# A graph attention network's node stage: the self part on ScalarE, the sum of two parts on VectorE

### What does this kernel compute?

```python
m = jax.nn.leaky_relu(x_l[src] + x_r[dst], negative_slope=0.2)
alpha = jnp.einsum('ehc,hc->eh', m, att)
amax = jax.lax.stop_gradient(jax.ops.segment_max(alpha, dst, num_segments=n))
ea = jnp.exp(alpha - amax[dst])
denom = jax.ops.segment_sum(ea, dst, num_segments=n)
w = ea / jnp.maximum(denom[dst], 1e-16)
out = jax.ops.segment_sum(w[:, :, None] * x_l[src], dst, num_segments=n)
out = out.reshape(n, H * C) + bias
return jax.nn.elu(out) + x
```

### Which lines change?

The self part moves from VectorE to ScalarE, as eight activations of 64 columns, one for each head, with the head's weight as scale. The sum of the two parts is a VectorE instruction into a buffer of its own, `oc`, in place of a transfer that GpSimd issued. The rings of `ta` and `ts` shrink from 5 and 4 buffers to 3 each. The elu's readers wait for the sum's semaphore and read `oc`.

```diff
...
         rd = sb("rd", [P, 4, H], F32, pc)
-        ta = sb("ta", [P, 5, D], F32, pc)
-        ts = sb("ts", [P, 4, D], F32, pc)
+        ta = sb("ta", [P, 3, D], F32, pc)
+        ts = sb("ts", [P, 3, D], F32, pc)
+        oc = sb("oc", [P, 3, D], F32, pc)
         mi = sb("mi", [P, 2, D], F32, pc)
...
         gs = sb("gs", [P, 6, D], F32, pc)
-        c_ld, c_ll, c_le, c_sx, c_sg, c_o = (
-            sems("c_" + n, k) for n, k in (("ld", 4), ("ll", 4), ("le", 12), ("sx", 12), ("sg", 6), ("o", 5)))
-        (c_mn, c_df, c_f, c_s, c_den, c_rd, c_w, c_ta, c_ts, c_ex, c_xq, c_x1, c_nm, c_sq, c_ve, c_rs,
+        c_ld, c_ll, c_le, c_sx, c_sg = (sems("c_" + n, k) for n, k in (("ld", 4), ("ll", 4), ("le", 12), ("sx", 12), ("sg", 6)))
+        (c_mn, c_df, c_f, c_s, c_den, c_rd, c_w, c_ta, c_ts, c_o, c_ex, c_xq, c_x1, c_nm, c_sq, c_ve, c_rs,
          c_tr1, c_x1T, c_up, c_hb, c_m8, c_i8, c_ix, c_oh, c_hm, c_trh, c_hT, c_dn, c_x2, c_nm2, c_sq2, c_ve2, c_rs2,
          c_sc, c_gs, c_b2) = (
-            sem("c_" + n) for n in ("mn df f s den rd w ta ts ex xq x1 nm sq ve rs tr1 x1T up hb m8 i8 ix oh hm "
+            sem("c_" + n) for n in ("mn df f s den rd w ta ts o ex xq x1 nm sq ve rs tr1 x1T up hb m8 i8 ix oh hm "
                                     "trh hT dn x2 nm2 sq2 ve2 rs2 sc gs b2").split())
...
         pairwise, fourwise = at_end(2), at_end(4)
-
-        def summed(t):
-
-            return c_o[t % 5], 16 * (t // 5 + 1)

...

-                def average(t):
-                    pool.wait_ge(c_ta, t + 1)
-                    pool.wait_ge(c_ts, t + 1)
-                    pool.dma_start(ta[:, t % 5, :], ts[:, t % 4, :], accum_op=ALU.add).then_inc(c_o[t % 5], 16)
-
                 def minus_mean1(p):
...

-                tiles_in_turn(NT, ((3, average), (9, pairwise(root1)), (6, pairwise(minus_mean1)), (15, fourwise(minus_mean2)),
+                tiles_in_turn(NT, ((9, pairwise(root1)), (6, pairwise(minus_mean1)), (15, fourwise(minus_mean2)),
                                     (20, fourwise(root2)), (1, later_rows)))
...
                     dve.wait_ge(c_w, b + 1)
-                    if t >= 5:
-                        dve.wait_ge(c_ex, t - 4)
-                        dve.wait_ge(c_xq, t - 4)
-                    nc.vector.tensor_tensor(heads(ta[:, t % 5, :]), heads(ai[:, t % 12, 0:XE], CE)[:, :, 0:C],
+                    if t >= 3:
+                        dve.wait_ge(c_o, t - 2)
+                    nc.vector.tensor_tensor(heads(ta[:, t % 3, :]), heads(ai[:, t % 12, 0:XE], CE)[:, :, 0:C],
                                             fe[:, b % 2, 0, s, :].unsqueeze(2).to_broadcast([P, H, C]), ALU.mult)\
...

-                def self_part(t):
-                    s, b = t % 4, t // 4
-                    dve.wait_ge(c_ll[s], 16 * (t // 4 + 1))
-                    if t >= 4:
-                        dve.wait_ge(*summed(t - 4))
-                    nc.vector.tensor_tensor(heads(ts[:, t % 4, :]), heads(li[:, s, :]),
-                                            fe[:, b % 2, 1, s, :].unsqueeze(2).to_broadcast([P, H, C]), ALU.mult)\
-                        .then_inc(c_ts, 1)
+                def average(t):
+                    dve.wait_ge(c_ta, t + 1)
+                    dve.wait_ge(c_ts, t + 1)
+                    if t >= 3:
+                        dve.wait_ge(c_ex, t - 2)
+                        dve.wait_ge(c_xq, t - 2)
+                    nc.vector.tensor_tensor(oc[:, t % 3, :], ta[:, t % 3, :], ts[:, t % 3, :], ALU.add).then_inc(c_o, 1)

                 def positive(t):
-                    dve.wait_ge(*summed(t))
+                    dve.wait_ge(c_o, t + 1)
                     dve.wait_ge(c_ld[t % 4], 16 * (t // 4 + 1))
...
                         dve.wait_ge(c_x1, t - 1)
-                    nc.vector.scalar_tensor_tensor(xq[:, t % 2, :], ta[:, t % 5, :], 0.0, xx[:, t % 4, :],
+                    nc.vector.scalar_tensor_tensor(xq[:, t % 2, :], oc[:, t % 3, :], 0.0, xx[:, t % 4, :],
                                                    ALU.max, ALU.add).then_inc(c_xq, 1)
...
                     (11, hidden), (5, negative), (0, once(larger, 0)), (21, fourwise(slopes)), (11, best), (2, listed_part),
-                    (0, once(below, 0)), (21, fourwise(shifts)), (11, its_number), (2, self_part),
+                    (0, once(below, 0)), (21, fourwise(shifts)), (11, its_number), (3, average),
                     (0, once(edge_share, 1)), (21, fourwise(shifts_up)), (11, number_f), (4, positive),
...

+                def self_part(t):
+                    s, b = t % 4, t // 4
+                    act.wait_ge(c_w, b + 1)
+                    act.wait_ge(c_ll[s], 16 * (t // 4 + 1))
+                    if t >= 3:
+                        act.wait_ge(c_o, t - 2)
+                    for h in range(H - 1):
+                        act.activation(heads(ts[:, t % 3, :])[:, h, :], heads(li[:, s, :])[:, h, :], ACT.Copy,
+                                       scale=fe[:, b % 2, 1, s, h:h + 1])
+                    act.activation(heads(ts[:, t % 3, :])[:, H - 1, :], heads(li[:, s, :])[:, H - 1, :], ACT.Copy,
+                                   scale=fe[:, b % 2, 1, s, H - 1:H]).then_inc(c_ts, 1)
+
                 def exp_of(t):
-                    act.wait_ge(*summed(t))
+                    act.wait_ge(c_o, t + 1)
                     if t >= 2:
                         act.wait_ge(c_x1, t - 1)
-                    act.activation(mi[:, t % 2, :], ta[:, t % 5, :], ACT.Exp).then_inc(c_ex, 1)
+                    act.activation(mi[:, t % 2, :], oc[:, t % 3, :], ACT.Exp).then_inc(c_ex, 1)

...

-                tiles_in_turn(NT, ((4, exp_of), (8, spread1), (0, exp_group), (12, copy_h), (19, spread2), (8, copy1),
+                tiles_in_turn(NT, ((4, exp_of), (2, self_part), (8, spread1), (0, exp_group), (12, copy_h), (19, spread2), (8, copy1),
                                    (25, scaled)))
...
```

### What does the profiler show before the change?

How to read it: one execution, slowest core, us unless ns; L and a number is a source line. 1 busy time by engine, 2 the same in 40 slices (tenths; PEclk the granted TensorE clock), 3 DMA queues, 4 the chain that set the end, 5 groups by cost and what they waited for, 6 DMA issues and landing times. The chain is left out here.

```text
span 2832.5 us, 43414 instructions
## 1 busy us (share of the span) xinstructions
PE 2188.9 (77%) x11528; PEld 1295.2 (46%) x11554; DVE 1731.1 (61%) x5087; ACT 1046.4 (37%) x2315; POOL 1723.1 (61%) x2143
## 2 busy tenths in 40 slices
PE   8999999947777756999978869999996577874000
PEld 3444444425555534666644326666664344442000
DVE  5777777624444438999941116777777365654666
ACT  1111111114545424777763325555554233432000
POOL 4555555476666517777536645777776555664776
PEclk9999999958888977999989979999998699997555
DMA  5655555447888749999959976777762699996999
GB/s 204 226 189 185 184 186 185 174 153 248 262 263 262 246 142 263 313 337 333 315 184 346 352 268 223 238 232 226 216 209 88 187 311 316 331 308 235 373 345 367
DMA packets 342530, 709.81 MB, mean 251 GB/s; under 512 B 49401, under 2 KB 54995, under 8 KB 342289
## 3 DMA queue, kind: packets, MB, share of 16 engines
q1 hardware_dynamic: 219368, 403.36, 40.8%
q0 software_dynamic: 88096, 239.10, 28.6%
q10 hardware_dynamic: 34825, 64.59, 6.3%
HBM read 415.92 MB, written 287.44 MB: 248 GB/s over the span
## 5 line engine op out<-in xcount | busy, mean ns | idle before, releaser
L2126 POOL DMA_INDIRECT xg<-n_rows,ids x219 | 218.7, 999 | 150.6 <-PE psum L154 60.4
L148 PE MATMUL psum<-wl,xT 128*128 128x512 f32 x632 | 288.8, 600 | 0.0
L148 PE MATMUL psum<-wg,yT 128*128 128x512 f32 x632 | 285.8, 595 | 0.0
L148 PE MATMUL psum<-wr,xT 128*128 128x512 f32 x632 | 284.1, 592 | 0.0
L337 ACT ACTIVATE xb<-xa,xsc 128x512 f32<-128x512 f32 x79 | 64.2, 813 | 480.8 <-POOL xsc L397 480.7
L2247 DVE COPY gT<-psum 128x512 f32<-128x512 f32 x219 | 143.3, 686 | 131.9 <-PE psum L154 66.7
L2308 POOL DMA_INDIRECT q<-slot_outputs,qs x158 | 166.8, 1056 | 73.9 <-issue 46.9
L1687 POOL DMA_INDIRECT slot_tokens<-sl x158 | 167.0, 1057 | 70.7 <-issue 66.0
L384 POOL TENSOR_TENSOR ve<-mv,epst 128x1 f32<-128x1 f32 x79 | 50.9, 645 | 254.3 <-DVE mv L439 254.3
L685 POOL DMA_INDIRECT gl<-xl_rows,idx x118 | 124.7, 1057 | 112.3 <-DVE vv L740 66.3
L154 PE MATMUL psum<-ident,xg 128*128 128x128 f32 x876 | 144.7, 300 | 62.0 <-issue 33.2
(11 more groups left out here) (323 smaller groups left out, 5413.0 us busy)
## 6 DMA issues: line engine op xcount, KB each, us to landing
slot_outputs<-yo ACTq DMA_DIRECT2D x54, 1024.0 KB
x_rows<-x SPq DMA_DIRECT2D x158, 256.0 KB
edge_sums<-eo SPq DMA_DIRECT2D x29, 1056.0 KB
edge_sums<-go SPq DMA_DIRECT2D x29, 1024.0 KB
xT<-in_xTt SPq DMA_DIRECT2D x79, 256.0 KB
xl_rows<-xl SPq DMA_DIRECT2D x79, 256.0 KB
xr_rows<-xr SPq DMA_DIRECT2D x79, 256.0 KB
residual_rows<-xb SPq DMA_DIRECT2D x79, 256.0 KB
```

Source lines behind the costliest of these rows:

```text
L148: last = nc.tensor.matmul(ps, lhs[:, k, :], rhs[:, k, :], start=(k == 0), stop=(k == DK - 1))
L2126: pool.indirect_dma_start(xg[:, t % 8, :], None, XN3, bass.IndirectOffsetOnAxis(ids[:, t:t + 1], 0), bounds_check=NP - 1, oob_is_err=False ...
```

### What were the times without the change?

| | before |
|---|---|
| time, median of 3 | 2849.64 us (2839.89 to 2858.16) |
| the profiled execution | 2834.24 us |
| its span | 2832.5 us |
| mean granted clock of TensorE | 0.892 |
| VectorE busy in the span | 1731.1 us (61%) |
| ScalarE busy in the span | 1046.4 us (37%) |
| GpSimd busy in the span | 1723.1 us (61%) |
| TensorE matmuls busy in the span | 2188.9 us (77%) |
| adding transfers, first and last issue | 1066.6 and 1418.0 us |

### What was expected?

The prediction took ScalarE to set the first node stage's pace after the change: 3.42 + 1.8 = 5.2 us a round, 0.7 us more in each of 79 rounds, about 55 us, giving 2905 us, range 2860 to 2955.

### Faster or slower?

Slower: a run takes 1.4% more time than it did.

The changed kernel takes 2887.39 us (median of 8, 2886.03 to 2890.66) against 2848.89 us (median of 8, 2839.89 to 2858.16) for the kernel before on the same chip. The ratio is 1.0136, 95% interval 1.0119 to 1.0153: slower by 38.5 us.

What follows compares the result with a forecast made beforehand.

Steps and rivals of the forecast that it cites:

- ScalarE becomes the pacemaker: First node stage: with eight added activations a tile ScalarE needs 5.2 us a round and sets the pace instead of VectorE.
- An activation of 64 columns with a scale from memory costs about 0.23 us: ScalarE, first node stage: each short activation lasts about 324 ns but occupies about 0.23 us back to back; eight, about 1.8 us.
- 0.7 us more in each of 79 rounds, about 55 us: First node stage: ScalarE's new pace lengthens every one of the 79 tile rounds by 0.7 us, about 55 us altogether.
- The round of 4.51 us and ScalarE's 3.42 us in it: First node stage before the change: a round takes 4.51 us, ScalarE is busy 3.42 of it, with 1.09 us to spare.
- 5.2: ScalarE's forecast need per round in the first node stage, in us: 3.42 plus 1.8 for the eight activations.
- 4.38: VectorE's busy time per round before the change, in us, in the first node stage's steady stretch; said to set the pace.
- VectorE trades an instruction for one as long: VectorE, first node stage: loses the 677 ns self part, gains a 128x512 sum of about the same length; effect nothing.
- Little waited for the transfer: First node stage: the adding transfer goes, but little that set the pace waited for it; no gain was counted.
- The rival named in the prediction: First node stage: ScalarE stays under 4.4 us, VectorE's idle 8.64 of 300 us vanishes; about 10 us faster, 2840; no separate chance.

### Why was the prediction right, and which term was mis-sized?

The main cause of the 38.5 us (1.4%) that the change costs: ScalarE got eight activations of 64 columns a tile, which cost it 1.91 us a round from start to start. With its 3.57 us of other work that makes 5.48 us, more than VectorE's 4.51, and the steady round, one with the steps of every engine under way, grew from 4.73 to 5.49 us. Two runs show it from both sides. With only the self part moved to ScalarE, and the adding transfers and the old buffers kept, the steady round was also 5.49 us and the ratio to the kernel before 1.0162. With everything as changed but one activation of 512 columns in place of the eight, it was 4.51 us and the ratio 0.9932.

- **ScalarE becomes the pacemaker: right.** From 1100 to 1400 us of the span it was busy 298.63 us after the change, from 227.54 before, and VectorE 260.50, from 291.36.
- **An activation of 64 columns with a scale from memory costs about 0.23 us: right, 0.239.** The prediction took it from 244 ns for 64 columns, 80 ns for a scale from memory and 0.09 us of overlap. With a constant scale it measured 0.146, so the scale was 0.093 us each, 0.74 us a round. The Trainium skill ("ScalarE: Activation LUTs", section "What ACT_TABLE_LOAD costs") states 186 ns + 0.833 ns a column, about 93 ns more for each pointer operand and 93 ns of overlap back to back; an estimate by it is 239 ns for this instruction and 146 with a constant, and the runs agree with both.
- **0.7 us more in each of 79 rounds, about 55 us: the term that was mis-sized; 41.5 us in the trace, 38.5 in the medians.** The steady round grew by 0.76 us. But the first 20 rounds, counted from the first `negative` (VectorE's last step of the elu, once a tile), did not grow: they took 80.5 us in place of 86.0. ScalarE has not all its steps there: the second norm's square begins 19 rounds into the stage and the scaled copy 25, 0.61 + 0.09 + 0.71 = 1.41 us together. With the eight it needs at most 4.07 us until the first of them begins and 4.77 until the second does, while most rounds that VectorE paces are of 4.23 to 4.79 us, so the eight hardly show (with one wide activation in their place these 20 rounds took 79.7 us). The 5.5 us gained lie in the first eight of these rounds (27.2 us in place of 33.1); the next twelve take 53.2 and 53.0. The increment belongs to the last 58 rounds: 47.0 us, less 5.5.
- **The round of 4.51 us and ScalarE's 3.42 us in it: both too short, and the errors nearly cancelled, which was luck.** 4.51 was the mean over the filling of the pipeline too; the steady round before was 4.73. ScalarE's steady work without the eight is 3.57 us from start to start, and its sum with them 5.48, not 5.2. So 5.2 - 4.51 came out close to 5.49 - 4.73. (A busy share does not give this work exactly: 0.758 x 4.73 = 3.59 us in the stretch from 1100 us, which has early rounds in it.) VectorE needs 4.51 us and not 4.38: that is the round in the run with one wide activation, where it never idles, and with the self part back on VectorE besides the sum, one instruction more, the round was 5.12. That the wrong mean round and VectorE's need are both 4.51 is chance.
- **VectorE trades an instruction for one as long: right.** 677 ns went, 674 came.
- **Little waited for the transfer: right of direct waits, but the move of the sum was worth more than nothing.** With ScalarE as pacemaker, the sum on VectorE in place of the transfers was worth 6.5 us, which the traces put in the early rounds. The kernel with one wide activation shows what the change would have been worth without the eight short ones: VectorE's idle time of 8.64 in 300 us vanished, the steady round fell by 0.22 us, and the kernel took 18.2 us less than the one before. The rival named in the prediction, about 10 us faster, was thus real in kind, and lacked only cheap activations. VectorE's waits in the kernel before, from 1150 to 1400 us (us in total, times, longest), show what its idle time there was:

```profile
DVE ts L1204 <- DMA li<-xl_rows: 7.7, 13, 1.3
...
DVE xq L1213 <- DMA ta<-ts: 0.3, 1, 0.3
```

It waited for the load of the node's own rows (`li`), and almost never for the adding transfer. With the self part on VectorE and the sum there too, in place of the transfers, it had no such wait in the same stretch, though its rounds were longer; the DMA share from 1100 to 1400 us was 0.77, from 1.05. So the waits did not need the self part's move to go. That the adding transfers made the loads late, on full DMA engines, fits this but was not tested by itself.

### What carries over to other kernels?

Before work is moved to an engine with "idle time", add up that engine's steady round from start to start, with the new instructions priced in the form that they will have: here eight pieces of 64 columns with a scale from memory cost 1.91 us where one of 512 columns costs 0.61. In these kernels a factor that differs along the row was one broadcast operand on VectorE (0.60 us from start to start), and a cut into eight pieces on ScalarE. In a staggered pipeline, count the rounds in which the engine has all its steps; in the others its sum can stay below that of the engine that has the pace, and then the increment does not show.

### What was not expected of the hardware?

In these traces the recorded durations grew when ScalarE was full, and its speed hardly changed. The exponential of 512 columns took 632 ns in the kernel before and 864 in the changed one, and 0.54 and 0.52 us from start to start. The 64-column activations were recorded with a mean of 575 ns in the changed kernel and a median of 441 with the adding transfers kept, at 0.239 us from start to start in both. With one wide activation, where ScalarE had some idle time, the exponential was back at 0.63 (`ts` is the wide activation, 0.61 us from start to start):

```profile
1251.68 0.63 ACT L1353 ACTIVATE mi<-oc 128x512 f32<-128x512 f32 x1
1252.20 0.72 ACT L1346 ACTIVATE ts<-li,fe 128x512 f32<-128x512 f32 x1
1252.81 0.72 ACT L1368 ACTIVATE sq<-x,sA 128x512 f32<-128x512 f32 x1
```

What the extra time is was not tested. A mean duration from a full engine is thus no price here; the distance to the next start is.
